# A macaron block (expert feed-forward, attention, expert feed-forward): ranking parts of 12 and 20 row tiles, scatters two at a time, output stored in two parts

## The chip, the cores and the metric

The kernel runs on one core of a Trainium2 chip. The metric is the device time of one execution in microseconds (us). Within a core there are five engines with a queue of their own each: PE (TensorE, matmuls), DVE (VectorE), ACT (ScalarE), POOL (GpSimd) and SP (SyncE, which only issues DMAs here). They wait for one another through semaphores, and each works through its own queue strictly in order.

## The reference

Sixteen sequences of 256 tokens, 128 numbers each, in float32. Three residual steps follow one another; `_ffn` and `_attn` have their own weights once, and both feed-forward steps use the same ones.

```python
x = x + 0.5 * ffn(layernorm(x))
x = x + attn(layernorm(x))
x = x + 0.5 * ffn(layernorm(x))

# ffn: top-1 of 8 experts
probs = softmax(xt @ Wr + br); gate = max(probs); idx = argmax(probs)
y = (relu(xt @ W1[idx] + b1[idx]) @ W2[idx] + b2[idx]) * gate      # 128 -> 512 -> 128
# attn: 16 heads of 64, q and k rotated, softmax(q k^T / 8) v, then @ Wo (1024 -> 128)
```

## The kernel before, in words

**Tiles.** The 4096 tokens are 32 row tiles of 128 tokens. `X` holds them in SBUF throughout; `XN` holds the normalised rows, and later the rows that come back from the experts.

**An expert feed-forward** has four stages. (1) Ranking: DVE measures and normalises the row tiles (`row_stats`, `aggregate`, `norm_stats`, `normalise`), PE turns them and multiplies by the router's weights (`turn_rows` L414, `logits` L432), DVE picks each token's expert and works out its place among the tokens of that expert (`route`: L589 to L678, with two small matmuls in between, `rank` L424 and L425). (2) Scatter: POOL writes each row tile with one indirect DMA (L878) into a DRAM buffer `grouped_x` that is sorted by expert, padded to groups of 128 rows of one expert. The buffer has been blanked by SP beforehand (L1423 for feed-forward 1, L1429 `blank_tokens` for feed-forward 2). (3) The multiplication loop over 48 groups, in rings of 4: SP loads a group (`XG`, L291), PE turns it (L335), DVE copies it (L797), ACT copies the expert's W1 (L483), PE multiplies by W1 (L358), DVE does the relu of even groups (L787) and ACT of odd ones (L492), PE multiplies by W2 (L374) two groups later, DVE adds b2 into `Y` (L808), and `Y` is stored. I call one turn of this loop a slot. (4) The rows come back: in feed-forward 1 SP stores `Y` to `grouped_y` (L296) and POOL gathers the row tiles with indirect DMAs (L915); in feed-forward 2 POOL scatters `Y` straight to `results` (L899) and SP loads them in order (L1464). DVE then adds them to `X` (`add_back`, L722).

**Parts.** Ranking and scatter are done in two parts, so that the first part's rows can be used early. In feed-forward 1 the parts are row tiles 0 to 15 and 16 to 31, and 24 groups each. DVE normalises both parts, then ranks both (`ffn_vector`). All engines begin the multiplication loop only when both parts are routed, since the expert numbers of all groups must be known to the loops (`s.routed` at `PARTS`). While the loop runs, POOL gathers the 16 row tiles of part 0 as soon as groups 0 to 23 are stored, and DVE adds them back in the last 16 slots: a hardware loop (`Fori`) of two passes of 4 slots waits for row tiles 0 to 7, a second of one pass waits for row tiles 8 to 15; then come the layer-norm numbers of row tiles 0 to 11 (`norm_stats`, L538 to L547, with a square root on ACT, L440, in the middle), and then the last 4 slots with row tiles 12 to 15.

**Attention** follows: 16 sequences (batches), each of 8 slots for a pair of heads. In a slot DVE multiplies by cosine and sine (L1203, L1204), SP moves rows of 32 partitions with four DMAs (the swap, L1412), POOL adds (L1369); that is done three slots ahead of the scores (L978). POOL also spreads the reciprocals (L1374), which PE turns (L995). The row tiles 16 to 31 of feed-forward 1 still come back here: POOL gathers two in each slot of batch 0, and DVE adds four back in each of batches 1 to 4 (`dve_rest`, two in each of slots 0 and 1), after a single wait for all 16 ahead of batch 1.

**Feed-forward 2** has parts of 24 and 8 row tiles, and of 32 and 16 groups. The first part is ranked and scattered within attention. The second is ranked by DVE within the slots of the multiplication loop (`route_late`), and its 8 scatters stand in POOL's queue one behind each of the `results` scatters of groups 18 to 25. SP loads group 32 when all of them have landed. At the end SP loads the results of 24 row tiles when 32 groups are stored, those of the last 8 when all are, and only then begins with the eight stores of the output.

Of the kernel before, what the change touches and what calls it, by code (L numbers as in the profile page):

```python
# [18 lines left out]
F32 = mybir.dt.float32  # L19
# [7 lines left out]
P = 128  # L27
# [7 lines left out]
NGP = PT + EXPERTS  # L35
NG = PARTS * NGP
# [50 lines left out]
def macaron_kernel(nc, x, wq, wk, wv, wo, wr, br, w1, b1, w2, b2, consts, out):  # L87
# [8 lines left out]
    grouped_y = [nc.dram_tensor(f"grouped_y{k}", [NGP * P, D], F32).ap() for k in range(PARTS)]  # L96
    results = nc.dram_tensor("results", [(TILES + NG) * P, D], F32).ap()

    with ExitStack() as ctx:
# [44 lines left out]
        Y = sb("Y", [P, RING, D])  # L144
# [33 lines left out]
        zero_fill = sem("zero_fill")  # L178
# [23 lines left out]
        def ffn_sems(n):  # L202
# [22 lines left out]
            s.y_stored = [sem(f"f{n}_y_stored{r}") for r in range(RING)]  # L225
# [44 lines left out]
        TOKENS = ((0, 16, 32), (0, 24, 32))  # L270
# [13 lines left out]
        def ffn_load_store(sp, s, n):  # L284
# [8 lines left out]
            def store(j):  # L293
                sp.wait_ge(s.y_out, j + 1)
                part, k = j // NGP, j % NGP
                sp.dma_start(grouped_y[part][k * P:(k + 1) * P, :], Y[:, j % RING, :]).then_inc(s.y_stored[j % RING], 16)  # L296

# [12 lines left out]
        def ffn_tensor(pe, s, n):  # L310
            if n == 0:
                for part in range(PARTS):
                    groups = range(TOKENS[0][part] // ROW, TOKENS[0][part + 1] // ROW)
                    for g in groups:
# [5 lines left out]
                        if g == 1:  # L320
                            for e in range(EXPERTS):
                                mm = pe.matmul(bank[(2, 7)[e // 4]][:, e % 4 * P:(e % 4 + 1) * P],
                                               Wr[:, e:e + 1].to_broadcast([P, P]), ident, start=True, stop=True)
                            mm.then_inc(wr_spread, 1)
# [3 lines left out]
                    rank(pe, s, 0, part, 3, 4, 0)  # L328

# [123 lines left out]
        def ffn_scalar(act, s, n):  # L453
            if n == 0:
                act_sqrt(act, of_part(0, 0), s.var_ready, 1, s.sqrt_ready)
                for g in range(TOKENS[0][1] // ROW):
                    turned_out(act, s, g)
                    if g == 1:
                        act.wait_ge(wr_spread, 1)
                        for k in range(2):  # L460
                            act.activation(Wr_all[:, k * 4 * P:(k + 1) * 4 * P], bank[(2, 7)[k]][:, :], ACT.Copy
                                           ).then_inc(wr_all_set, 1)
                act_sqrt(act, of_part(0, 1), s.var_ready, 2, s.sqrt_ready)
                exps(act, s, 0, 0)
# [65 lines left out]
            for r in range(RING):  # L530
                if n == 0 and r == 2:
                    act_sqrt(act, slice(0, PT - RING), ln2_var, 1, ln2_sqrt)
# [147 lines left out]
        def route(dve, s, part):  # L680
# [8 lines left out]
            route_gate(dve, s, 0, part)  # L689
# [844 lines left out]
```

## Time and profile before

| | us |
|---|---|
| median of 3 runs | 998.89 (997.22 to 1000.02) |
| the profiled execution, its own time | 995.51 |
| its span in the trace | 993.7 |
| PE busy | 890.2 (90%) |
| DVE busy | 692.0 (70%) |
| ACT busy | 602.2 (61%) |
| POOL busy | 361.7 (36%) |

The span is what the trace covers from the first to the last instruction; 1.8 us of the execution lie around it. A timeline row gives start, duration, engine, line, operation, output<-input, count, and in brackets how long the engine had been idle before it and what ended that. `SPq` and `DVEq` are the queues' own instructions, such as the issue of a DMA.

### The profile page before, as it was taken

To read this page: it belongs to the slowest core of one execution; us is meant where nothing else is said; L and a number is where in the kernel's file an instruction comes from. 1 tells how busy PE (TensorE), PEld (TensorE's weight loads), DVE (VectorE), ACT (ScalarE), POOL (GpSimd) and SP (SyncE) were. 2 spreads that over 40 slices of the span, in tenths; PEclk is the share of its full clock that TensorE was granted. 3 is DMA by queue.
4 is the path that set the end of the run, shared out by engine and by line. 5 is a ranking of instruction groups with operands and counts; after the bars stand their busy time and mean duration, and the time that the engine had idled before them with its cause. 6 is when DMAs were issued, how large, how long until landed. Compare 5 with 4: busy or idle time off the path is not lost.

```text
span 993.7 us, 22974 instructions
## 1 busy us (share of the span) xinstructions
PE 890.2 (90%) x6369; PEld 670.5 (67%) x6370; DVE 692.0 (70%) x1827; ACT 602.2 (61%) x1823; POOL 361.7 (36%) x406
## 2 busy tenths in 40 slices
PE   4549996889999999999999999999999999889793
PEld 3549986656666666666666666666666666579793
DVE  6636665747878678676766767767687898688454
ACT  2125653656666667767676677676677767656351
POOL 0375230662323232332332333232332377425642
PEclk9569998999999999999999999999999999999897
DMA  9962231322121212211212212212211132112235
GB/s 296 303 154 79 83 86 30 92 69 53 44 53 42 53 43 53 53 48 48 51 44 53 53 45 51 50 46 53 53 48 48 44 80 67 48 47 71 70 91 162
DMA packets 79548, 73.44 MB, mean 74 GB/s; under 512 B 13664, under 2 KB 57728, under 8 KB 79488
## 3 DMA queue, kind: packets, MB, share of 16 engines
q1 hardware_dynamic: 74880, 63.30, 24.9%
q0 software_dynamic: 4608, 9.46, 3.2%
q8 instruction: 22, 0.36, 0.2%
q14 instruction: 38, 0.31, 0.1%
HBM read 20.24 MB, written 18.92 MB: 39 GB/s over the span
## 4 chain that ended last, share of the span: by engine, by line
PE 70%; DVE 8%; issue 7%; POOL 5%; ACT 4%; DMA 4%; DVEq 1%; SPq 0%; ACTq 0%; POOLq 0%
PE bank L987 13%; PE bank L978 12%; PE bank L1005 12%; PE bank L961 8%; PE bank L358 6%; PE bank L374 6%; PE bank L1013 4%; PE bank L967 4%; PE bank L995 3%; POOL XN L915 2%; POOL grouped_x L878 2%; ACT E L1123 1%; DVE X L722 1%; POOL qk L1369 1%; ACT w_raw L1116 1%
## 5 line engine op out<-in xcount | busy, mean ns | idle before, releaser
L1369 POOL TENSOR_TENSOR qk<-qk,w_raw 128x512 f32<-128x512 f32 x128 | 163.4, 1277 | 462.0 <-DMA w_raw<-rot_w 461.9
L1123 ACT ACTIVATE E<-bank,negmax 128x256 f32<-128x256 f32 x512 | 238.6, 479 | 11.7 <-DVE negmax L1210 10.6
L1210 DVE TENSOR_REDUCE negmax<-bank 128x2 f32<-128x512 f32 x256 | 164.0, 682 | 64.2 <-PE bank L978 63.5
L987 PE MATMUL bank<-con,E 128*128 128x128 f32 x1024 | 164.4, 283 | 12.9 <-ACT ET L1116 1.6
L987 PEld LDWEIGHTS bank<-con,E 128*128 128x128 f32 x1024 | 107.2, 140 | 92.5 <-issue 92.1
L978 PE MATMUL bank<-qk 64*128 64x256 f32 x1024 | 145.2, 402 | 2.3 <-POOL qk L1369 2.3
L1203 DVE TENSOR_TENSOR qk<-bank,con 128x512 f32<-128x512 f32 x128 | 87.7, 686 | 82.5 <-PE bank L961 81.1
L978 PEld LDWEIGHTS bank<-qk 64*128 64x128 f32 x1024 | 88.1, 186 | 56.6 <-issue 37.1
L1116 ACT ACTIVATE ET<-bank 128x512 f32<-128x512 f32 x128 | 76.7, 599 | 77.6 <-PE bank L987 77.5
L1116 ACT ACTIVATE w_raw<-bank 128x512 f32<-128x512 f32 x128 | 76.8, 600 | 76.8 <-PE bank L987 75.4
L483 ACT ACTIVATE W_tile<-W 128x512 f32 x96 | 60.2, 629 | 103.9 <-PE bank L358 93.6
L358 PE MATMUL bank<-XT,W_tile 128*128 128x128 f32 x768 | 106.3, 283 | 10.4 <-DVE shared L787 9.7
L1123 ACT ACTIVATION_READ_ACCUMULATOR E<-bank,negmax 128x1 f32 x512 | 108.6, 212 | 0.0
L358 PEld LDWEIGHTS bank<-XT,W_tile 128*128 128x128 f32 x768 | 97.0, 198 | 13.2 <-issue 7.1
L374 PE MATMUL bank<-W,shared 128*128 x768 | 103.8, 280 | 0.4 <-DVE Y L808 0.3
L374 PEld LDWEIGHTS bank<-W,shared 128*128 128x128 f32 x768 | 95.4, 196 | 0.9 <-issue 0.8
L1204 DVE TENSOR_TENSOR rot_w<-bank,con 128x512 f32<-128x512 f32 x128 | 87.0, 679 | 0.0
L961 PE MATMUL bank<-xT_hi,w_hi 128*128 128x256 f32 x256 | 84.1, 329 | 1.7 <-DVE xT_lo L1194 0.9
L878 POOL DMA_INDIRECT grouped_x<-XN,place x64 | 65.3, 1021 | 54.8 <-DVE place L658 37.4
L1013 PE MATMUL bank<-shared,Wo 128*128 128x256 f32 x256 | 76.6, 381 | 0.3 <-DVE shared L1221 0.3
L961 PE MATMUL bank<-xT_lo,w_hi 128*128 128x256 f32 x256 | 72.7, 284 | 0.0
L961 PE MATMUL bank<-xT_hi,w_lo 128*128 128x256 f32 x256 | 71.8, 280 | 0.0
(125 smaller groups left out, 1431.5 us busy)
## 6 DMA issues: line engine op xcount, KB each, us to landing
w_raw<-rot_w SPq DMA_DIRECT2D x512, 64.0 KB
XG<-grouped_x SPq DMA_DIRECT2D x48, 64.5 KB
grouped_x<-blank SPq DMA_DIRECT2D x2, 1536.0 KB, 11.1
XG<-grouped_x SPq DMA_DIRECT2D x48, 64.0 KB, 1.9
grouped_y<-Y SPq DMA_DIRECT2D x48, 64.0 KB, 1.5
grouped_x<-blank SPq DMA_DIRECT2D x1, 2064.0 KB, 20.6
X<-in_x SPq DMA_DIRECT2D x4, 512.0 KB, 7.2
W<-in_w SPq DMA_DIRECT2D x1, 2048.0 KB, 13.6
```

The lines of the kernel that those rows point to most:

```text
L358: mm = pe.matmul(bank[1 + p][:, c * P:(c + 1) * P], W1_tile[:, p, c * P:(c + 1) * P], XT[:, p, :], start=True, stop=True)
L374: mm = pe.matmul(bank[5 + p][:, 0:D], HT[:, (r - 2) % RING, c, :], W2[:, bass.ds(e2 * (FC * D) + c * D, D)], start=(c == 0), stop=(c == FC ...
L961: mm = pe.matmul(bank[P_BANK][:, kind * SEQ:(kind + 1) * SEQ], ws[:, 2 * kind + half, cols], xs[:, :], start=(a == 0), stop=(a == 2))
L978: mm = pe.matmul(bank[2 * p + x][:, t * SEQ:(t + 1) * SEQ], qk[rows, j, 0, t * P:(t + 1) * P], qk[rows, j, 1, :], start=True, stop=True)
L987: mm = pe.transpose(bank[T_BANK][:, kt * SEQ + t * P:kt * SEQ + (t + 1) * P], E[:, g % 2, x, t, kt * P:(kt + 1) * P], ident)
L1005: mm = pe.matmul(bank[PV_BANK][HEAD * x:HEAD * x + HEAD, 0:SEQ], V[:, half, kt, i * HEAD:(i + 1) * HEAD], ET[g % 2][:, x, kt * SEQ:(kt + 1 ...
L1013: mm = pe.matmul(bank[WO_BANK][:, 0:SEQ], Wo[:, g, :], OT[:, g, :], start=(g == 0), stop=(g == NP - 1))
L1116: act.activation(ET[g % 2][:, x, :], bank[T_BANK][:, :], ACT.Copy).then_inc(et_set, 1)
L1123: ins = act.activation(E[:, p, x, t, :], bank[2 * p + x][:, t * SEQ:(t + 1) * SEQ], ACT.Exp, bias=negmax[:, p, x, t:t + 1], accum_out=tota ...
L1203: dve.tensor_tensor(qk[:, j, :, :].rearrange("p k s -> p (k s)"), bank[P_BANK][:, :], cos_t, ALU.mult)
L1210: dve.tensor_reduce(negmax[:, p, x, :], bank[2 * p + x][:, :].rearrange("p (t s) -> p t s", t=QT), AX.X, ALU.max, negate=True).then_inc(ma ...
L1369: pool.tensor_tensor(pair, pair, w_raw[:, g % 2, :], ALU.add).then_inc(qk_set, 1)
```

## The change

1. **Feed-forward 1 in parts of 12 and 20 row tiles** (20 and 28 groups). DVE ranks part 0 before it normalises part 1; the gates of both parts are worked out last. The eight matmuls that spread the router's weights over all partitions go behind part 0's ranking on PE, and their two copies on ACT behind part 1's square root. Each part's blanking has its own semaphore. POOL gathers 12 row tiles in the loop and 20 in attention's batch 0, three a slot. DVE adds the 12 back in three unrolled passes of 4 slots, aggregates each tile's statistics four slots later, and the last 4 slots hold no add-back but the two halves of the layer-norm numbers. In attention five row tiles are added back in each of batches 1 to 4; batch 1 waits for row tiles 12 to 19 only, batch 2 for the rest.
2. **The blanking for feed-forward 2** is no longer issued at the start (two DMAs of 3.1 MB together) but as twelve of 4 groups each, one behind the swap of each of the first 12 slots of batches 1 and 2.
3. **Feed-forward 2**: the eight scatters of part 1 stand two by two behind the `results` scatters of groups 14 to 17; `Y` is a ring of 8 there.
4. **The end**: the six output stores of row tiles 0 to 23 stand ahead of the wait for all 48 groups.

```diff
-    GROUPS = ((0, 24, 48), (0, 32, 48))
+    GROUPS = ((0, 20, 48), (0, 32, 48))
+    EARLY_TILES = GROUPS[0][1] - EXPERTS
+    Y_RING = (RING, 2 * RING)
-        TOKENS = ((0, 16, 32), (0, 24, 32))
+        TOKENS = ((0, EARLY_TILES, 32), (0, 24, 32))
...
         def ffn_vector(dve, s, n):
             if n == 0:
+                row_stats(dve, 0)
+                aggregate(dve, tiles_of(0, 0))
+                norm_stats(dve, of_part(0, 0), s.var_ready, s.sqrt_ready, 1)
+                normalise(dve, s, tiles_of(0, 0))
+                row_stats(dve, 1)
+                route(dve, s, 0)
+                aggregate(dve, tiles_of(0, 1))
+                norm_stats(dve, of_part(0, 1), s.var_ready, s.sqrt_ready, 2)
+                normalise(dve, s, tiles_of(0, 1))
+                route(dve, s, 1)
                 for part in range(PARTS):
-                    row_stats(dve, part)
-                    aggregate(dve, tiles_of(0, part))
-                    norm_stats(dve, of_part(0, part), s.var_ready, s.sqrt_ready, part + 1)
-                    normalise(dve, s, tiles_of(0, part))
-                route(dve, s, 0)
-                route(dve, s, 1)
+                    route_gate(dve, s, 0, part)
...
             if n == 0:
-                back = NG // RING - PT // RING
-                half_back = back + PT // RING // 2
-                for first, end, groups in ((1, back, ()), (back, half_back, (0, 1)), (half_back, last, (2, 3))):
...
-                norm_stats(dve, slice(0, PT - RING), ln2_var, ln2_sqrt, 1)
+                back = last - EARLY_TILES // RING
+                with dve.Fori(1, back) as q:
+                    for r in range(RING):
+                        tile(q, r)
+                for q in range(back, last):
+                    for r in range(RING):
+                        tile(q, r)
+                        t = (q - back) * RING + r
+                        if r == 0:
+                            dve.wait_ge(s.gathered[t // ROW], 16 * ROW)
+                        add_back(dve, s, t)
+                        dve.wait_ge(s.added, t + 1)
+                        dve.bn_stats(stats[:, t, :], X[:, t, :]).then_inc(s.measured, 1)
+                        if q > back:
+                            dve.wait_ge(s.measured, t - RING + 1)
+                            aggregate(dve, range(t - RING, t - RING + 1))
                 for r in range(RING):
                     tile(last, r, ahead=r < RING - 1, more=r < 2)
-                    t = (last - back) * RING + r
-                    add_back(dve, s, t)
-                    dve.wait_ge(s.added, t + 1)
-                    dve.bn_stats(stats[:, t, :], X[:, t, :]).then_inc(s.measured, 1)
+                    if r == 0:
+                        dve.wait_ge(s.measured, EARLY_TILES)
+                        aggregate(dve, range(EARLY_TILES - RING, EARLY_TILES))
+                        norm_begin(dve, of_part(0, 0), ln2_var)
+                    if r == 2:
+                        norm_end(dve, of_part(0, 0), ln2_sqrt, 1)
...
-                    t = TOKENS[1][1] + k - 18
-                    if TOKENS[1][1] <= t < TILES:
+                    for t in range(TOKENS[1][1] + 2 * (k - 14), TOKENS[1][1] + 2 * (k - 14) + 2):
+                        if TOKENS[1][1] <= t < TILES:
...
-                    for k in range(2):
-                        gather(pool, ffn[0], PT + 2 * g + k)
+                    for t in range(EARLY_TILES + 3 * g, min(EARLY_TILES + 3 * g + 3, TILES)):
+                        gather(pool, ffn[0], t)
...
+        def blank_tokens(sp, k):
+            part = 0 if k < GROUPS[1][1] // FILL else 1
+            at = (k * FILL - GROUPS[1][part]) * P
+            sp.dma_start(grouped_x[1][part][at:at + FILL * P, :].rearrange("(n p) d -> p n d", p=P),
+                         blank[:, :].unsqueeze(1).to_broadcast([P, FILL, D + 1])).then_inc(token_fill, 16)
...
                     sp_swap(sp, b, g)
+                    k = NP * (b - 1) + g
+                    if 0 <= k < FILLS:
+                        blank_tokens(sp, k)
...
-            for g in range(TILES // ROW):
-                sp.wait_ge(ffn[1].added, ROW * (g + 1))
-                sp.dma_start(out_t[:, ROW * g:ROW * g + ROW, :], X[:, ROW * g:ROW * g + ROW, :]).then_inc(out_done, 16)
+                for g in groups:
+                    sp.wait_ge(ffn[1].added, ROW * (g + 1))
+                    sp.dma_start(out_t[:, ROW * g:ROW * g + ROW, :], X[:, ROW * g:ROW * g + ROW, :]).then_inc(out_done, 16)
```

The last hunk stands inside the loop over the two parts, behind the loads of `results`.

DVE at the start, between the first normalising and the first routing (`XN` are the normalised rows, `R` the router's numbers, `place` the destination rows). Before:

```order
L567 TENSOR_SCALAR XN<-X,mv,ln 128x128 x16
L557 BN_STATS stats<-X 128x6 x16
L562 BN_AGGR mv<-stats 128x2 x16
L538 TENSOR_SCALAR ln<-mv 128x16
L543 RECIPROCAL ln<-ln 128x16
```

and now:

```order
L570 TENSOR_SCALAR XN<-X,mv,ln 128x128 x12
L560 BN_STATS stats<-X 128x6 x20
L586 COPY b_col<-bank 128x32
L592 TENSOR_TENSOR R<-bank,br_all 128x96
L611 TENSOR_REDUCE small<-R 128x12
```

The routing of part 0 now follows its own normalising; the aggregation and normalising of part 1 stand behind it.

DVE at the end of feed-forward 1's loop, ahead of its last 4 slots (`mv` mean and variance, `ln` the layer-norm numbers, `XT` the turned group, `shared` the relu's output). Before:

```order
L844 BN_STATS stats<-X 128x6
L837 REGISTER_ALU
L837 COMPARE_AND_BRANCH
L562 BN_AGGR mv<-stats 128x2 x12
L538 TENSOR_SCALAR ln<-mv 128x12
L543 RECIPROCAL ln<-ln 128x12
L544 TENSOR_TENSOR ln<-ln 128x12
L545 TENSOR_TENSOR ln<-ln 128x12
L546 TENSOR_SCALAR ln<-ln 128x12
L547 RECIPROCAL ln<-ln 128x12
L797 COPY XT<-bank 128x128
L787 ISA
```

and now, from the first of the last 4 slots on:

```order
L818 TENSOR_TENSOR Y<-bank,b_all 128x128
L565 BN_AGGR mv<-stats 128x2 x4
L541 TENSOR_SCALAR ln<-mv 128x12
L804 COPY XT<-bank 128x128
L781 TENSOR_LOAD expert_of
L818 ISA
L818 TENSOR_TENSOR Y<-bank,b_all 128x128
L794 ISA
L794 TENSOR_SCALAR shared<-bank,b_col 128x128
```

The `RECIPROCAL` that needs ACT's square root now stands two slots behind the `TENSOR_SCALAR` that ACT waits for, not right behind it.

POOL in feed-forward 2's loop. Before:

```order
L899 DMA results<-Y,token 10240x128 x19
L878 DMA grouped_x<-XN,place 2048x129
L899 DMA results<-Y,token 10240x128
L878 DMA grouped_x<-XN,place 2048x129
L899 DMA results<-Y,token 10240x128
```

and now:

```order
L910 DMA results<-Y,token 10240x128 x15
L889 DMA grouped_x<-XN,place 2048x129 x2
L910 DMA results<-Y,token 10240x128
L889 DMA grouped_x<-XN,place 2048x129 x2
L910 DMA results<-Y,token 10240x128
```

The first scatter of part 1 stands behind 15 `results` scatters instead of 19, and the eighth behind 18 instead of 26.

## Rows read from the trace of the kernel before

**Rows 1.** The chain from the last scatter of part 0 to the first W1.
```profile
57.06 4.64 DMA grouped_x<-XN,place
...
64.67 2.05 PE bank L358 x8
```
**Rows 2.** Timeline of the ranking: start, duration, engine, line, operation [idle <- releaser].
```profile
13.50 4.19 DVE L567 TENSOR_SCALAR XN<-X,mv,ln 128x128 f32<-128x128 f32 x16
...
29.65 0.29 DVE L589 TENSOR_TENSOR R<-bank,br_all 128x128 f32<-128x128 f32 x1
...
37.36 0.17 DVE L658 CAST place<-small 128x16 uint32<-128x16 f32 x1
...
43.17 0.29 DVE L589 TENSOR_TENSOR R<-bank,br_all 128x128 f32<-128x128 f32 x1 [4.15 <-PE bank L432]
...
51.69 0.18 DVE L670 CAST expert_of<-expert_f 128x24 int32<-128x24 f32 x1
...
52.59 1.22 DVE L701 TENSOR_REDUCE wr_sum<-Wr_all 128x8 f32<-128x1024 f32 x1
```
**Rows 3.** Windows: PE, PEld, DVE, ACT, POOL busy (count), PEclk, DMA share, GB/s.
```profile
31.00:44.00 13.00, 11.25 (x52) 10.92 (x52) 6.82 (x27) 2.39 (x4) 4.96 (x5) 0.50 1.10 315
```
**Rows 4.** Timeline of PE in feed-forward 1's last 16 slots.
```profile
119.98 1.06 PE L358 MATMUL bank<-XT,W_tile 128*128 128x128 f32 x8
...
127.56 1.06 PE L358 MATMUL bank<-XT,W_tile 128*128 128x128 f32 x8
...
161.45 2.04 PE L358 MATMUL bank<-XT,W_tile 128*128 128x128 f32 x8 [5.44 <-DVE shared L787]
...
164.66 1.06 PE L358 MATMUL bank<-XT,W_tile 128*128 128x128 f32 x8
```
**Rows 5.** Timeline of DVE there.
```profile
146.95 1.13 DVE L787 TENSOR_SCALAR shared<-bank,b_col 128x128 f32<-128x128 f32 x4
...
150.25 1.12 DVE L787 TENSOR_SCALAR shared<-bank,b_col 128x128 f32<-128x128 f32 x4
...
158.35 0.23 DVE L543 RECIPROCAL ln<-ln 128x12 f32<-128x12 f32 x1 [3.77 <-ACT ln L440]
```
**Rows 6.** Timeline of batch 0 and the head of batch 1: POOL, then PE.
```profile
190.82 1.29 POOL L1369 TENSOR_TENSOR qk<-qk,w_raw 128x512 f32<-128x512 f32 x1
...
193.92 0.95 POOL L915 DMA_INDIRECT XN<-grouped_y,place  x1 [0.30 <-issue]
194.89 1.28 POOL L1369 TENSOR_TENSOR qk<-qk,w_raw 128x512 f32<-128x512 f32 x1
...
223.67 0.44 PE L995 MATMUL bank<-con,Y 128*128 128x128 f32 x2 [2.98 <-DVE shared L1221]
```
**Rows 7.** Timeline of feed-forward 2's loop: POOL, then PE.
```profile
909.78 0.97 POOL L899 DMA_INDIRECT results<-Y,token  x1 [1.06 <-DVE Y L808]
...
935.61 0.97 POOL L878 DMA_INDIRECT grouped_x<-XN,place  x1 [0.30 <-issue]
...
939.86 0.47 PE L335 MATMUL bank<-con,XG 128*128 128x128 f32 x1 [6.52 <-DMA XG<-grouped_x]
...
947.68 1.06 PE L358 MATMUL bank<-XT,W_tile 128*128 128x128 f32 x8
```
**Rows 8.** Timeline of the end: SP's stores, DVE's last wait.
```profile
983.62 6.98 SPq L1469 DMA_DIRECT2D out<-X  x8
985.57 2.19 DVE L722 SCALAR_TENSOR_TENSOR X<-XN,half_gate,X 128x128 f32<-128x128 f32 x8 [6.35 <-DMA XN<-results]
```
**Rows 9.** Timeline of batch 2, slot 0: an add-back beside POOL, and one alone.
```profile
266.84 1.19 DVE L722 SCALAR_TENSOR_TENSOR X<-XN,half_gate,X  x1
...
268.43 0.35 DVE L722 SCALAR_TENSOR_TENSOR X<-XN,half_gate,X  x1
...
266.60 1.27 POOL L1369 TENSOR_TENSOR qk<-qk,w_raw 128x512 f32<-128x512 f32 x1 [4.06 <-DMA w_raw<-rot_w]
```
**Rows 10.** SP's queue: the blanking for feed-forward 2.
```profile
35.84 13.71 SPq L1429 DMA_DIRECT2D grouped_x<-blank  x2
```

More of the change, by code:

```diff
@@ L177, in macaron_kernel @@
         const_set = sem("const_set")
-        zero_fill = sem("zero_fill")
+        zero_fill = [sem(f"zero_fill{k}") for k in range(PARTS)]
         w1_in = sem("w1_in")
@@ L224, in ffn_sems @@
             s.y_out = sem(f"f{n}_y_out")
[L225 removed]
+            s.y_stored = [sem(f"f{n}_y_stored{r}") for r in range(Y_RING[n])]
             s.gathered = [sem(f"f{n}_gathered{r}") for r in range(TILES // ROW)]
@@ L328, in ffn_tensor @@
                     rank(pe, s, 0, part, 3, 4, 0)
+                    if part == 0:
+                        for e in range(EXPERTS):
+                            mm = pe.matmul(bank[(2, 7)[e // 4]][:, e % 4 * P:(e % 4 + 1) * P],
+                                           Wr[:, e:e + 1].to_broadcast([P, P]), ident, start=True, stop=True)
+                        mm.then_inc(wr_spread, 1)
             def turn_x(j, r, q):
@@ L831, in multiply @@
             if n == 0:
-                back = NG // RING - PT // RING
-                half_back = back + PT // RING // 2
-                for first, end, groups in ((1, back, ()), (back, half_back, (0, 1)), (half_back, last, (2, 3))):
-                    for g in groups:
-                        dve.wait_ge(s.gathered[g], 16 * ROW)
-                    with dve.Fori(first, end) as q:
-                        for r in range(RING):
-                            tile(q, r)
-                            if groups:
-                                t = (q - back) * RING + r
-                                add_back(dve, s, t)
-                                dve.wait_ge(s.added, t + 1)
-                                dve.bn_stats(stats[:, bass.ds(t, 1), :].squeeze(1),
-                                             X[:, bass.ds(t, 1), :].squeeze(1)).then_inc(s.measured, 1)
@@ L893, in ffn_gpsimd @@
                 results_stored(pool, s, 0)
-                for t in range(PT):
+                for t in tiles_of(0, 0):
                     gather(pool, s, t)
@@ L1258, in dve_slot @@
                 dve_measure(dve, b - 1)
-            if rest and g < 2:
-                dve_rest(dve, b, 2 * g)
-                dve_rest(dve, b, 2 * g + 1)
+            if rest and g < 3:
+                for k in range(2 * g, min(2 * g + 2, 5)):
+                    dve_rest(dve, b, k)
             dve_dots(dve, b, g)
             if isinstance(b, int) and b == REST_AT - 1 and 3 <= g < 7:
-                wide = (TILES - PT + RING) // 4
-                at = PT - RING + wide * (g - 3)
+                wide = (TILES - EARLY_TILES) // 4
+                at = EARLY_TILES + wide * (g - 3)
                 if g == 3:
```

95 lines of the change are left out of this document (45 added, 50 removed).

## The prediction

> **What bounds the kernel now.** PE is busy for 90% of the span (the page's busy shares, in the table above), and the page's chain lies mostly on it, so what counts is where PE stands still or runs slowly. I went through PE's timeline stage by stage and asked at each gap who ended it. Most of attention has no gap worth naming. Five places have one, each of another cause:
>
> - *The start.* W1 of the first group begins at 64.67 us. Part 0's last scatter was issued at 57.06 and landed 4.64 us later [rows 1]. The scatters of row tiles follow one another every 0.97 + 0.30 = 1.27 us, as such a scatter still does later [rows 7], from the moment at which DVE has part 0's places, 37.53 [rows 2]. PE's work for part 1's ranking fills the window from 31 to 44 with 11.25 us, at a granted clock of 0.50, the level of 1.2 GHz [rows 3].
> - *The last slots of feed-forward 1.* PE's W1 matmuls come every (127.56 - 119.98) / 4 = 1.895 us before them. From 127.56 to the last one at 164.66 there are 14 steps, 37.1 us for 26.5 at that pace: 10.6 us are lost [rows 4]. One wait is 5.44 us of it; behind it DVE had waited 3.77 for ACT's square root [rows 4, 5]. The rest is the register work of DVE's looped add-backs, a wait for gathered rows, and the slower clock after the gap (2.04 us for eight matmuls instead of 1.06 [rows 4]).
> - *The border between batches 0 and 1.* PE idles for 2.98 us [rows 6], since DVE waits there for the last of 16 gathers.
> - *Feed-forward 2, group 32.* PE idles for 6.52 us; the eighth scatter of part 1 had been issued at 935.61 only [rows 7].
> - *The end.* The first output store is issued at 983.62 and the eight issues take 6.98 us [rows 8].
>
> **The change, part by part.** All times are those of the profiled execution.
>
> *Ranking, 12 row tiles first.* Normalising starts about 1.1 us earlier (four measurements and aggregations fewer), and 12 tiles take 12 x 4.19/16 = 3.1 us [rows 2]: done at 15.5. DVE then measures 20 tiles, to 19.7. PE's logits of three groups of four tiles I put at 21.3, now that the 16 matmul passes of the router's weights no longer stand between them. Routing to the places took 37.53 - 29.65 = 7.9 us [rows 2]; with 96 columns instead of 128 I take 7.2, so they are there at 28.5. Twelve scatters then need 0.3 + 11 x 1.27 + 4.64 and have landed at 47.4: group 0 is no longer what comes last. What comes last is part 1. DVE aggregates and normalises it from 29.3, and its first four rows are there at 33.7. Four groups took PE about (11.25 - 1.2) / 4 = 2.5 us each, the 1.2 for part 0's rank matmuls [rows 3]; five take 12.8 with the hand-overs and end at 46.6. Routing them took 51.87 - 43.17 = 8.7 us [rows 2]; at 160 columns 9.3, so all is routed at 56.0. Two gates now stand between that and the loop, 0.8 us each (one lies between the cast at 51.69 and the sum at 52.59), and the sum itself, 1.22 [rows 2]: DVE is free at 58.8, first W1 at 59.6. **Gain 5.1 us.** Full clock on PE would give up to 6 more. Routing in proportion to its columns would be 10.9 instead of 9.3, and five groups at 3 us would cost 2: 3.5 less.
>
> *Part 1's scatters*, 20 x 1.27 from 55.3 and 4.64 to land, are through at 85. SP wants to load group 20 when group 17 has been turned, near 88. Covered by 3 us; each one beyond would be paid.
>
> *The last slots of feed-forward 1.* Group 19 is stored four slots sooner than group 23 was, so the 12 gathers start near 104, 15 us ahead of the first add-back. In the pass that was straight already DVE took 150.25 - 146.95 = 3.3 us for a pair of slots [rows 5]; two single aggregations at about 0.2 make it 3.7, against 2 x 1.895 = 3.79 for PE. It just fits. The square root now has two slots between question and answer. **Gain 9.7 us** of the 10.6. Bounds: 5.5, if the unrolled slots are no faster than the looped ones were, and 10.6.
>
> *Batch 0.* POOL's slot is 194.89 - 190.82 = 4.07 us with two gathers; a third adds 0.95 + 0.30 [rows 6] and makes it 5.3, the size of PE's own slots. The additions stand three slots ahead of use, but the first reciprocals are used as soon as POOL has spread them, so I take 1.2 us once. The 2.98 are saved, because batch 1 waits only for rows gathered in POOL's first three slots. **Gain 1.8 us.** Bounds: four more gathers fully on the path, 4 x 1.25 = 5.0, leave -2.0; none leaves 3.0.
>
> *Five add-backs a batch.* Here an add-back that ran into POOL's addition took 1.19 us instead of 0.35 [rows 9]. The fifth goes into slot 2, in which DVE has idle time. I take 0.1 for it and 0.02 for its measurement, in four batches: **cost 0.5.** All four hit: 4 x 0.84 = 3.4.
>
> The Trainium skill ("SBUF — State Buffer", section "SBUF: two separate sides") gives a cause for such a row: GpSimd and a VectorE instruction with two SBUF inputs take a shared pair of ports under an exclusive lock, and the one that comes second is blocked for the whole instruction of the other. By that rule, the trace agrees, with 1.19 beside 0.35 us while POOL's addition ran from 266.60 to 267.87; if the fifth add-back meets one each time, the sum is 2.9 us smaller.
>
> *Twelve blanking DMAs.* Together they cost SP 13.71 us of issue [rows 10], 1.14 each, in slots of 4.7 us or more. A late swap has cover: POOL had idled 4.06 us before its addition [rows 9], and that addition is three slots ahead of its scores. Nothing taken; the cover is the lead of three slots, and without it each us of DMA would be paid twelve times. That they leave the start gives nothing either, since no load of weights comes last there.
>
> *Feed-forward 2.* POOL comes to the result of group 14 at 909.78 [rows 7]. Everything of part 1 is ready then: its last normalising stands ahead of this group's b2 add on DVE. Eleven instructions at 1.27 put the eighth scatter at 923.8, not 935.61. PE went on 939.86 - 935.61 = 4.25 us behind it; now group 32 is there at 928.0, and PE asks for it at 939.86 - 6.52 = 933.3 [rows 7]. POOL falls 8 x 1.27 - 3 x 0.63 = 8.3 us behind DVE, and `Y`'s ring of 8 holds 8 x 1.895 = 15.2. So the gap goes, and the slower clock after it: W1 of group 30 ended with the busy stretch at 933.3, 1.06 us after its start, and group 33's began at 947.68 [rows 7]. That is 15.4 us for 3 x 1.895 = 5.7. **Gain 9.7 us.** Bound below: 6.5, the gap alone.
>
> *The end.* The last issue ended at 983.62 + 6.98 = 990.6, and the span ends 3.1 us later, at 993.7. The last tiles were added by 985.57 + 2.19 = 987.8 [rows 8]. Now the last store goes out right behind that, 0.5 us of issue and the same 3.1: 991.4. The six others lie beside the last slots. **Gain 2.3 us**, between 1 and 4.
>
> Sum: 5.1 + 9.7 + 1.8 - 0.5 + 9.7 + 2.3 = **28.1 us**. The profiled execution of 995.5 would become 967.4. The median of the runs shown is 3.4 above it; I forecast the median, 998.9 - 28.1 = **970.8**. A measurement of this kernel can tell about 0.3%, or 3 us, from no change.
>
> **The rivals.**
>
> 1. *Thin margins give way.* POOL's slot of 5.3 us sets batch 0 (-2.0 instead of 1.8), and the unrolled slots stay as slow as the looped ones (5.5 instead of 9.7): gain 20.1, time 978.8. For it: 3.7 against 3.79. Against: three slots of lead, and the 3.3 measured.
> 2. *The ports.* Each fifth add-back meets POOL's addition: gain 25.2, time 973.7. For it: the row of 1.19. Against: it is a matter of phase, and the slot has idle time.
> 3. *PE ranks part 1 at the full clock.* Routing ends 6 us sooner, gain 34.1, time 964.8. For it: the router's weights keep PE at work a few us before. Against: it then idles some 5 us, and the row of such a stretch shows 0.50 [rows 3].
> 4. *The scatters do not come earlier*, because the places or the last rows of part 1 are late and POOL waits with the results queued behind. Gain 18.4, time 980.5. Against: the order on DVE.
> 5. *Slower than before*, by the blanking. It decides from the point at which a swap is later than its cover, which I put at 5 us of the three slots. If one blanking DMA held the swap behind it as long as all twelve took to issue, 13.71 us, each of 12 slots would lose 13.71 - 5 = 8.7: 104 us, less my 28, time 1075. Even 2.6 us beyond the cover would do to show as slower. Against: the 13.71 moved all 3.1 MB.
>
> **How the numbers follow.** My forecast 0.63 (gain 24 to 32), rival 1 0.14, rival 2 0.09, rival 3 0.08, rival 4 0.04, rival 5 0.02. The range of 963 to 981 takes in rivals 1 to 4 and leaves out rival 5 and sums in which several outer bounds fall together. Faster by over 0.3%: all but rival 5, less 0.01 for such sums, 0.97; within 0.3%: 0.01; slower: 0.02.
>
> **What would show it.** First W1 near 59.6, behind logits of part 1 at half clock. W1 matmuls every 1.9 us to the 48th, which begins near 150. POOL slots of 5.3 us in batch 0, and no gap of PE at batch 1. No gap at group 32, and granted clock 1.0 through feed-forward 2. Two output stores behind the last load. I am wrong if PE has gaps in batches 1 and 2 (the blanking), if W1 comes every 2.2 us in the unrolled slots, or if the first W1 isn't there before 62.

## The result and the profile after

The changed kernel takes 967.26 us (median of 4 runs, 966.93 to 967.7), the kernel before beside it 998.06 (4 runs, 995.6 to 1000.02): a ratio of 0.9685 with a 95% interval of 0.9667 to 0.9703, faster by 3.15%. The forecast was 970.8, within 963 to 981. The profiled executions differ by 995.51 - 966.93 = 28.6 us, the medians by 30.8; the profiled execution of before lies at the low end of its runs. The terms below are compared with the profiled pair.

The head of the page of the kernel after: span and busy times.

```profile
span 965.1 us, 22935 instructions
...
PE 890.8 (92%) x6369; PEld 671.8 (70%) x6370; DVE 690.0 (71%) x1827; ACT 602.1 (62%) x1823; POOL 363.0 (38%) x406
```

PE's busy time hardly changed (890.2 us before); what shrank is the time in which it stood still. The timeline of the start, DVE, PE, POOL and SP's queue (its duration is that of the issues together):

```profile
22.00 0.26 DVE L592 TENSOR_TENSOR R<-bank,br_all 128x96 f32<-128x96 f32 x1 [2.17 <-PE bank L436]
...
47.26 0.32 DVE L592 TENSOR_TENSOR R<-bank,br_all 128x160 f32<-128x160 f32 x1 [8.90 <-PE bank L436]
...
56.70 0.18 DVE L673 CAST expert_of<-expert_f 128x28 int32<-128x28 f32 x1
...
58.54 1.22 DVE L708 TENSOR_REDUCE wr_sum<-Wr_all 128x8 f32<-128x1024 f32 x1
...
15.98 1.72 PE L436 MATMUL bank<-Wr,XNT 128*128 128x8 f32 x8
...
34.48 1.97 PE L418 MATMUL bank<-con,XN 128*128 128x128 f32 x8 [5.91 <-DVE XN L570]
...
60.83 2.05 PE L362 MATMUL bank<-XT,W_tile 128*128 128x128 f32 x8 [3.21 <-DVE XT L804]
...
43.67 0.97 POOL L889 DMA_INDIRECT grouped_x<-XN,place  x1 [0.31 <-issue]
...
45.94 19.42 SPq L294 DMA_DIRECT2D XG<-grouped_x  x8
```

Read it from the bottom. The last of part 0's scatters is issued at 43.67 and SP loads the first group at 45.94, 2.27 us later, where it had been 4.64 [rows 1]. What comes last is now DVE: it waits 8.90 us for part 1's logits, routes from 47.26 to 56.88, has the gates and the sum behind it, and PE begins at 60.83 instead of 64.67.

The rows at 22.00 and 15.98 show something else. Part 0 is now ranked at the lower clock: eight logit matmuls take 1.72 us. In the kernel before the 16 passes of the router's weights stood between part 0's pieces, and behind them the same eight took 0.96:

```profile
21.91 0.96 PE L432 MATMUL bank<-Wr,XNT 128*128 128x8 f32 x8
```

The last W1 matmuls of feed-forward 1; then DVE, two b2 adds four pairs of slots apart and its first reciprocal behind ACT's square root, against [rows 4, 5]:

```profile
130.05 1.06 PE L362 MATMUL bank<-XT,W_tile 128*128 128x128 f32 x8
...
149.01 1.06 PE L362 MATMUL bank<-XT,W_tile 128*128 128x128 f32 x8
150.79 1.06 PE L362 MATMUL bank<-XT,W_tile 128*128 128x128 f32 x8
...
134.21 0.29 DVE L818 TENSOR_TENSOR Y<-bank,b_all 128x128 f32<-128x128 f32 x1 [0.37 <-PE bank L378]
...
150.05 0.29 DVE L818 TENSOR_TENSOR Y<-bank,b_all 128x128 f32<-128x128 f32 x1 [0.36 <-issue]
151.58 0.22 DVE L546 RECIPROCAL ln<-ln 128x12 f32<-128x12 f32 x1
```

From 130.05 to 149.01 are ten steps of 1.896 us: no slot is longer than the rest. DVE's pairs follow at (150.05 - 134.21) / 4 = 3.96 us, and the reciprocal waits for nothing. Batch 0, POOL and PE, against [rows 6]; then one add-back that ran into POOL's addition and, in slot 2 of batch 1, the fifth:

```profile
189.77 1.29 POOL L1386 TENSOR_TENSOR qk<-qk,w_raw 128x512 f32<-128x512 f32 x1
...
191.45 0.44 PE L1009 MATMUL bank<-con,Y 128*128 128x128 f32 x2 [0.23 <-POOL Y L1391]
...
195.08 1.28 POOL L1386 TENSOR_TENSOR qk<-qk,w_raw 128x512 f32<-128x512 f32 x1
...
203.46 0.95 POOL L927 DMA_INDIRECT XN<-grouped_y,place  x1 [0.30 <-issue]
...
208.10 1.18 DVE L729 SCALAR_TENSOR_TENSOR X<-XN,half_gate,X 128x128 f32<-128x128 f32 x1
...
219.63 0.34 DVE L729 SCALAR_TENSOR_TENSOR X<-XN,half_gate,X 128x128 f32<-128x128 f32 x1
```

POOL's slot is 195.08 - 189.77 = 5.31 us; PE waits for it once, for 0.23 us, and has no gap where batch 1 begins. The last of the 20 gathers is issued at 203.46. Feed-forward 2 and the end, against [rows 7, 8]:

```profile
893.58 0.97 POOL L910 DMA_INDIRECT results<-Y,token  x1 [1.06 <-DVE Y L818]
...
907.63 0.98 POOL L889 DMA_INDIRECT grouped_x<-XN,place  x1 [0.30 <-issue]
...
943.69 9.86 SPq L1491 DMA_DIRECT2D out<-X  x6
...
959.95 2.19 DVE L729 SCALAR_TENSOR_TENSOR X<-XN,half_gate,X 128x128 f32<-128x128 f32 x8 [6.39 <-DMA XN<-results]
961.12 1.43 SPq L1491 DMA_DIRECT2D out<-X  x2
```

The eighth scatter comes 14.05 us behind the result of group 14, where it was 25.83, and PE's timeline has no gap behind 893.25. Six output stores lie beside the last slots, two behind the last addition.

Stage by stage, from those marks (us):

| from | to | before | after | gain | forecast |
|---|---|---|---|---|---|
| start | first W1 | 64.67 | 60.83 | 3.84 | 5.1 |
| first W1 | 48th W1 | 99.99 | 89.96 | 10.03 | 9.7 |
| 48th W1 | first W1 of feed-forward 2 | 708.46 | 706.21 | 2.25 | 1.8 - 0.5 = 1.3 |
| first W1 of feed-forward 2 | issue of the last result | 107.23 | 97.70 | 9.53 | 9.7 |
| issue of the last result | end | 13.35 | 10.4 | 2.95 | 2.3 |
| sum | | | | 28.6 | 28.1 |

### The profile page after: what moved, and what is told of

Its sections match the earlier page's. It is cut to its first block, busy times and chain, and to the rows that moved or that the text cites. A ratio compares the mean times of both kernels' runs of the same rounds, so it can differ in the third digit from the quotient of the medians.

```text
span 965.1 us, 22935 instructions
## 1 busy us (share of the span) xinstructions
PE 890.8 (92%) x6369; PEld 671.8 (70%) x6370; DVE 690.0 (71%) x1827; ACT 602.1 (62%) x1823; POOL 363.0 (38%) x406
## 4 chain that ended last, share of the span: by engine, by line
PE 79%; DVE 8%; issue 4%; ACT 3%; POOL 2%; DMA 2%; DVEq 1%; SPq 0%; ACTq 0%; POOLq 0%
PE bank L1001 13%; PE bank L992 13%; PE bank L1019 13%; PE bank L975 8%; PE bank L362 8%; PE bank L378 7%; PE bank L1027 4%; PE bank L981 4%; PE bank L1009 3%; ACT E L1137 2%; PE bank L436 1%; PE bank L339 1%; ACT w_raw L1130 1%; DVE X L729 1%; DVE negmax L1224 1%
## 5 line engine op out<-in xcount | busy, mean ns | idle before, releaser
L378 PE MATMUL bank<-W,shared 128*128 x768 | 101.5, 276 | 0.1
L378 PEld LDWEIGHTS bank<-W,shared 128*128 128x128 f32 x768 | 93.2, 192 | 0.7 <-issue 0.5
```

The source lines that it names most:

```text
L378: mm = pe.matmul(bank[5 + p][:, 0:D], HT[:, (r - 2) % RING, c, :], W2[:, bass.ds(e2 * (FC * D) + c * D, D)], start=(c == 0), stop=(c == FC ...
```

## The experiments

Each is an edit to the changed kernel, but for two to the kernel before. Medians, with that of before on the same chip in brackets. Where a stage is given, it is between the same marks as above. The kernel before took 998.06 us beside the changed kernel and 997.91 to 999.83 beside these runs, so a difference of two medians is good to about 1 us; where it is small, the stages of the traces decide.

### What the start owes to the order, to the blanking, and to the split

The order of the ranking alone, in the kernel before with 16 and 16 row tiles:

```diff
-                for part in range(PARTS):
-                    row_stats(dve, part)
...
-                    normalise(dve, s, tiles_of(0, part))
-                route(dve, s, 0)
-                route(dve, s, 1)
+                normalise(dve, s, tiles_of(0, 0))
+                row_stats(dve, 1)
+                route(dve, s, 0)
...
+                normalise(dve, s, tiles_of(0, 1))
+                route(dve, s, 1)
```

> The kernel before (998.1 us), 16 and 16 row tiles, with the new order of the ranking alone: part 0 routed ahead of part 1's normalisation, router weights spread behind part 0's ranks, the gates last, a semaphore for each half of the zeroes. Theory: the order brings all of the gain at the start and somewhat more than the 12/20 split does, since part 1 has 16 tiles to normalise and route; first W1 near 60.0, so 998.1 - 4.6 = 993.5. The end of feed-forward 1 keeps its loss of 10 us. Rival: it is the split that lets the first group go early; then the first W1 stays at 63 to 65 and the time at 996 to 998.

Measured: 998.09 us (998.5), ratio 0.9994 (0.9985 to 1.0004). First W1 at 63.93. The rival stood, though not for its reason. The timeline of POOL and of SP's queue:

```profile
36.21 13.07 SPq L1432 DMA_DIRECT2D grouped_x<-blank  x2
...
53.16 1.01 POOL L881 DMA_INDIRECT grouped_x<-XN,place  x1 [0.31 <-issue]
...
60.70 8.97 SPq L291 DMA_DIRECT2D XG<-grouped_x  x9
```

The last scatter of part 0 is issued 3.9 us sooner than in the kernel before [rows 1], and yet SP gets to the load only 7.54 us behind it. The 3.1 MB of blanking stand ahead of it: from 52 to 56 us the busy share of the core's 16 DMA engines reads 1.18.

The same with the blanking moved as well:

```diff
-            blank_tokens(sp)
             ffn_load_store(sp, ffn[0], 0)
...
                     sp_swap(sp, b, g)
+                    k = NP * (b - 1) + g
+                    if 0 <= k < FILLS:
+                        blank_tokens(sp, k)
```

> The kernel before (998.5 us), 16 and 16 row tiles, with the new order of the ranking and with the twelve blanking DMAs in batches 1 and 2; the order alone gave nothing (0.9994 of the time before), and the changed kernel with the blanking at the start lost 3.8 us there. Theory: the two need one another: the 13 us of blanking on SP and on the DMA queues delay the scatters and the first loads as much as the old order did. Together: part 0's scatters land near 56.5, what comes last is the sum at 60.2, first W1 near 61.2, so 998.5 - 3.5 = 995. Rival: with 16 tiles scattered after 33.8 the last scatter still comes last, first W1 at 63 or later, 997 to 998.5.

Measured: 994.67 us (997.91), ratio 0.9966 (0.9954 to 0.9978). The same two rows, and PE:

```profile
53.06 1.01 POOL L881 DMA_INDIRECT grouped_x<-XN,place  x1 [0.30 <-issue]
...
55.36 12.23 SPq L291 DMA_DIRECT2D XG<-grouped_x  x9
...
61.21 2.04 PE L358 MATMUL bank<-XT,W_tile 128*128 128x128 f32 x8 [2.90 <-DVE XT L800]
```

With the scatter issued at the same moment, the load follows after 2.30 us; the DMA share from 52 to 56 us reads 0.15. The first W1 comes at the forecast 61.2. The reverse, the changed kernel with its blanking back at the start:

```diff
-                    k = NP * (b - 1) + g
-                    if 0 <= k < FILLS:
-                        blank_tokens(sp, k)
...
+            for k in range(FILLS):
+                blank_tokens(sp, k)
             ffn_load_store(sp, ffn[0], 0)
```

> The changed kernel (967.3 us) with its twelve blanking DMAs issued at the start again, behind the loads of the weights, and none in batches 1 and 2. Theory: they cost nothing in attention, since a swap has three slots of cover, and nothing at the start, since no load comes last there: 967.3 +- 0.7. Rival A: they delay swaps in attention, then this version is faster by more than 1 us. Rival B: at the start they hold back the scatters and the first loads of groups, then the first W1 comes later than at 60.83 and the time is 2 us or more longer.

Measured: 972.22 us (970.88 to 973.69, 5 runs; 999.83), 5.0 above the changed kernel. Rival B stood. SP's queue:

```profile
36.63 18.99 SPq L1436 DMA_DIRECT2D grouped_x<-blank  x12
55.66 9.32 SPq L294 DMA_DIRECT2D XG<-grouped_x  x6
```

Twelve issues take SP 18.99 us, so it asks for the first group only at 55.66, though the last of part 0's scatters had been issued at 43.62; that load then needs 7.91 us, and the first W1 is back at 64.6. This is not quite the old placement: the kernel before sent the same bytes in two issues of 13.71 us together [rows 10]. What holds the first group here is SP's own queue and then the load itself; in the run with the order alone it was the scatters in flight. So of the 3.84 us of the start, order and blanking together make 64.67 - 61.21 = 3.46 and the split the last 0.4. The order alone makes 0.74, and order and split with the blanking left at the start 0.05. The blanking moved under the old order was not run; an estimate from [rows 1], with 2.3 us in place of the 4.64, puts its first W1 near 62.3, so that it would not be worthless alone.

The Trainium skill ("Trainium Kernel Development and Optimization", section "Key Constraints") says that DMAs issued from SP, ACT and POOL run on the same 16 engines and interleave. The traces agree: part 0's last scatter was through in 2.30 us without SP's blanking in flight and in 7.54 us with it.

### The last slots of feed-forward 1

```diff
-                for r in range(RING):
-                    tile(last, r, ahead=r < RING - 1, more=r < 2)
-                    if r == 0:
...
-                        norm_begin(dve, of_part(0, 0), ln2_var)
-                    if r == 2:
-                        norm_end(dve, of_part(0, 0), ln2_sqrt, 1)
+                norm_stats(dve, of_part(0, 0), ln2_var, ln2_sqrt, 1)
+                for r in range(RING):
+                    tile(last, r, ahead=r < RING - 1, more=r < 2)
```

> The changed kernel with the whole normalisation statistics of part 0 (last aggregation, variance, wait for ACT's square root, reciprocals) ahead of the last four slots of feed-forward 1; the add-backs stay unrolled. Theory: DVE waits some 3.8 us for ACT again and PE has a gap of some 5 us with half clock behind it: 967.3 + 7 = 974 (972 to 976). Rival: the looped add-backs were what cost, then 967 to 969.

Measured: 975.07 us (998.5), 7.8 above the changed kernel. From the first W1 to the 48th it is 6.4 us more (96.40 against 89.96), and the 48th itself takes 1.91 us instead of 1.06. The theory stood: PE's gap is the old one, behind DVE's wait for the square root.

```profile
153.67 2.05 PE L362 MATMUL bank<-XT,W_tile 128*128 128x128 f32 x8 [5.04 <-DVE shared L794]
...
157.21 1.91 PE L362 MATMUL bank<-XT,W_tile 128*128 128x128 f32 x8
...
150.97 0.23 DVE L546 RECIPROCAL ln<-ln 128x12 f32<-128x12 f32 x1 [3.85 <-ACT ln L444]
```

The other half, add-backs in a loop again:

```diff
-                for q in range(back, last):
+                for g in range(EARLY_TILES // ROW):
+                    dve.wait_ge(s.gathered[g], 16 * ROW)
+                with dve.Fori(back, last) as q:
...
-                        if q > back:
-                            dve.wait_ge(s.measured, t - RING + 1)
-                            aggregate(dve, range(t - RING, t - RING + 1))
```

> The changed kernel with the twelve add-backs of feed-forward 1 in one looped pass of three (rows addressed by registers, all three groups of gathers waited for ahead of it, all aggregations at the end); the norm stays split. Theory: a looped slot pair takes DVE 4.2 to 4.4 us instead of 3.9, PE's W1 follow at 2.1 to 2.2 instead of 1.9, and twelve aggregations stand together in the last slots: 967.3 + 4 (969 to 974). Rival: the loop costs nothing and the norm's wait was all of it: 967.3 +- 1.

Measured: 970.11 us (998.5), 2.9 above the changed kernel; from the first W1 to the 48th it is 2.7 us more. The start and the end of four pairs of DVE's slots:

```profile
133.23 1.13 DVE L794 TENSOR_SCALAR shared<-bank,b_col 128x128 f32<-128x128 f32 x4
...
150.14 1.12 DVE L794 TENSOR_SCALAR shared<-bank,b_col 128x128 f32<-128x128 f32 x4
```

A looped pair takes DVE 16.91 / 4 = 4.23 us, above PE's 3.79, inside what was expected; unrolled it was 3.96, and PE kept its pace. The edit also moves the aggregations out of these slots, so that the looped pair is slower with less work in it. The two halves, 6.4 and 2.7, add up to 9.1 of the 10.03.

### The wait at the border of batch 1

```diff
-            for g in range(first_rest, first_rest + 2):
+            for g in range(first_rest, TILES // ROW):
                 dve.wait_ge(ffn[0].gathered[g], 16 * ROW)
             dve_batch(dve, 1, rest=True)
-            for g in range(first_rest + 2, TILES // ROW):
-                dve.wait_ge(ffn[0].gathered[g], 16 * ROW)
```

> The changed kernel with DVE waiting ahead of batch 1 for all 20 gathered rows instead of the first eight. Theory: that wait was the gap of 2.98 us at the border; POOL issues its last gather in slot 6 of 5.3 us each, so the gap comes back at 2 to 3 us: 967.3 + 2.5. Rival: the gathers end a slot sooner than before (three a slot, seven slots), so the wait ends on time and nothing changes: 967.3 +- 0.7.

Measured: 967.82 us (998.5), 0.6 above the changed kernel. The theory fell and the rival stood. POOL's last gather, and PE at the border:

```profile
202.97 0.95 POOL L927 DMA_INDIRECT XN<-grouped_y,place  x1 [0.30 <-issue]
...
207.66 0.44 PE L1009 MATMUL bank<-con,Y 128*128 128x128 f32 x2 [0.40 <-DVE shared L1235]
```

With three gathers a slot POOL issues the 20th at 202.97, a slot before the border, and PE's only gaps there are 0.40 and 0.15 us. The last gather of the kernel before was issued at 218.49, only 2.2 us ahead of the point where PE began to wait [rows 6]; here it is 4.3 us ahead. So the gap of 2.98 us was closed by packing the gathers, and the shorter wait is worth about half a us.

### Feed-forward 2

```diff
-                    for t in range(TOKENS[1][1] + 2 * (k - 14), TOKENS[1][1] + 2 * (k - 14) + 2):
+                    for t in range(TOKENS[1][1] + k - 18, TOKENS[1][1] + k - 18 + 1):
```

> The changed kernel with feed-forward 2's last eight scatters one at a time from group 18 on, as before; Y keeps eight rows. Theory: the time of the eighth scatter decides. It is issued near 935.6 - 16 = 919.6 again instead of 907.6, PE has its gap of some 6.5 us at group 32 and the slower clock behind it: 967.3 + 9.5 = 976.8. Rival: the longer ring of Y was the cure, because results waited for their slot: 967 to 969.

Measured: 976.07 us (975.89 to 976.2, 4 runs; 999.83), 8.8 above the changed kernel; 976.8 had been expected. From the first W1 of feed-forward 2 to the last result it is 8.3 us more. The gap is back:

```profile
920.28 0.96 POOL L889 DMA_INDIRECT grouped_x<-XN,place  x1 [0.30 <-issue]
...
924.43 0.48 PE L339 MATMUL bank<-con,XG 128*128 128x128 f32 x1 [6.33 <-DMA XG<-grouped_x]
```

The ring of Y alone:

```diff
-    Y_RING = (RING, 2 * RING)
+    Y_RING = (RING, RING)
```

> The changed kernel with Y at four rows in feed-forward 2; the scatters stay two at a time from group 14 on. Theory: POOL falls 8.3 us behind DVE, and a result needs some 2 us more to land, while four rows hold 4 x 1.895 = 7.6 us: DVE waits for a row of Y, PE stands some 3 us, and with a slow clock behind it the time is 2 to 6 us longer, 969 to 973. Rival: the ring does not matter, 967.3 +- 0.7.

Measured: 970.46 us (970.22 to 971.71, 5 runs; 999.83), 3.2 more. DVE's waits from 895 to 950, summed, with their count and the longest:

```profile
DVE Y L818 <- DMA results<-Y,token: 6.4, 4, 2.9
```

DVE waits four times for a row of Y to be stored, 6.4 us in all; 1.7 us of that reach PE as gaps of 0.65 and 1.05. The ratio to the kernel before, 0.9709 (0.9694 to 0.9725), still touches that of the changed kernel, so the size of the loss, some 2 to 4 us, is less sure than its cause. The early scatters make most of the gain; without the longer ring part of it is lost again.

### The end

```diff
-                for g in groups:
-                    sp.wait_ge(ffn[1].added, ROW * (g + 1))
...
+            for g in range(TILES // ROW):
+                sp.wait_ge(ffn[1].added, ROW * (g + 1))
```

> The changed kernel with all eight output stores behind the last load of results, as before. Theory: the span's tail goes back by what it gained, 2.95 us: 970.2 +- 0.7. Rival: the tail became shorter for another reason (the last results reach DVE sooner), 967.3 +- 0.7.

Measured: 970.95 us (970.79 to 972.35, 5 runs; 999.83), 3.7 more, at the upper edge of what the theory gave. In the trace the last stage is 13.2 us instead of 10.4, which is 2.8 of it. The stores, and DVE's last addition:

```profile
960.56 6.97 SPq L1491 DMA_DIRECT2D out<-X  x8
962.66 2.19 DVE L729 SCALAR_TENSOR_TENSOR X<-XN,half_gate,X 128x128 f32<-128x128 f32 x8 [7.04 <-DMA XN<-results]
```

### What the start still holds

The gates and the sum were on the path. They fit where DVE stands still:

```diff
-                route(dve, s, 1)
-                for part in range(PARTS):
-                    route_gate(dve, s, 0, part)
+                route_gate(dve, s, 0, 0)
                 dve.wait_ge(wr_all_set, 2)
                 link(dve, dve.tensor_reduce(wr_sum[:, :], ...
+                route(dve, s, 1)
...
             route_one_hot(dve, s, 0, part)
+            if part == 1:
+                route_gate(dve, s, 0, 1)
```

> The changed kernel with the ends of the routing put where DVE stands still: part 0's gate and the sum over the spread router weights ahead of part 1's routing (DVE idles 8.90 us there), part 1's gate ahead of its counts (DVE idles 1.53 us there). Theory: after expert_of at 56.7 only the copy of the first rows is left on DVE, so what comes last is ACT's copy of W1, 58.51 + 0.58; first W1 near 59.3 instead of 60.83, the time 1.5 us shorter, 965.8 +- 0.7. Rival: PE is not ready sooner or the gap only moves behind, 967.3 +- 0.7.

Measured: 966.02 us (965.21 to 966.92, 5 runs; 997.91), 1.2 less, and what comes last is ACT's copy:

```profile
59.23 2.08 PE L362 MATMUL bank<-XT,W_tile 128*128 128x128 f32 x8 [1.57 <-ACT W_tile L486]
```

The first W1 comes 1.6 us sooner; the intervals of the two kernels' ratios overlap, so the time alone would not show it.

Then PE's clock. It had stood still for 5.91 us ahead of part 1 and ranked it at 1.2 GHz. An edit fills that time with work whose result nobody reads:

```diff
                         mm.then_inc(wr_spread, 1)
+                        pe.wait_ge(b1_set, 1)
+                        for _ in range(16):
+                            pe.matmul(bank[5][:, 0:P], ident, ident, start=True, stop=True)
```

> The changed kernel with sixteen more matmuls of the identity into bank 5 behind the router weights' (their result is overwritten unread), which take PE from 28.6 up to the first rows of part 1 at 34.5. Theory: PE's durations are those of 1.2 GHz in both parts of the ranking, since it stands still between its pieces; kept at work it goes to 2.4 GHz, eight logit matmuls take 0.9 us instead of 1.7, part 1's routing starts up to 5 us sooner and the first W1 comes at 56 to 57: time 962 to 964. Rival: the clock stays where it was, and the sixteen end at 36.0, 1.5 us too late: 967.3 to 969.

Measured: 966.74 us (966.22 to 968.9, 5 runs; 997.91), no difference that can be told from noise. PE:

```profile
24.93 3.67 PE L330 MATMUL bank<-con,Wr 128*128 128x128 f32 x16
28.40 3.91 PE L335 MATMUL bank<-con 128*128 128x128 f32 x32
34.50 0.66 PE L421 MATMUL bank<-con,XN 128*128 128x128 f32 x4 [2.20 <-DVE XN L573]
...
38.55 1.72 PE L439 MATMUL bank<-Wr,XNT 128*128 128x8 f32 x8
```

That is half of an answer: the 32 passes of the filler took 0.122 us each where the router's took 0.229, so PE had gone to 2.4 GHz by then. They ended at 32.3; behind 2.20 us of idle time four passes still took 0.66 us, and then the logits take 1.72 us again. More filler and the early gates together:

```diff
-                        for _ in range(16):
+                        for _ in range(26):
```

> The changed kernel with the gates and the sum early, and with 26 matmuls of the identity behind the router weights' instead of 16. The sixteen ran at the full clock (3.91 us for 32 passes, where the router weights' sixteen passes took 3.67), ended at 32.3, and after 2.20 us of idle time PE ranked part 1 at 1.2 GHz as ever. 26 of them end near 34.7, so PE has no gap there. Theory: the clock that PE has when part 1's rows come decides; without the gap part 1 is ranked at 2.4 GHz, its routing starts near 42 instead of 47.2, the first W1 comes at 53.5 to 55, and the time is 960 to 962. Rival: the clock falls in the ranking all the same, because logits and turns leave gaps; then the first W1 stays at 58 to 59.5 and the time at 965 to 966.5.

Measured: 961.18 us (960.96 to 963.32, 5 runs; 999.63), ratio 0.9622 (0.9605 to 0.9638), 6.1 us less than the changed kernel and outside its interval. PE:

```profile
27.64 5.97 PE L335 MATMUL bank<-con 128*128 128x128 f32 x52
34.36 0.66 PE L421 MATMUL bank<-con,XN 128*128 128x128 f32 x4 [0.75 <-DVE XN L573]
...
38.37 0.96 PE L439 MATMUL bank<-Wr,XNT 128*128 128x8 f32 x8
...
54.41 2.08 PE L365 MATMUL bank<-XT,W_tile 128*128 128x128 f32 x8 [1.58 <-ACT W_tile L489]
```

With 0.75 us of idle time in place of 2.20 the logits of a group take 0.96 us instead of 1.72, routing starts at 42.41 instead of 47.26, and the first W1 comes at 54.41. Two things differ from the run with 16, the shorter idle time and a filler that is 2 us longer; which of them keeps the clock up was not separated. This version beats both kernels.

## Why the prediction was right, and where it was not

- **The median, 970.8 forecast, 967.26 measured.** The gain was only 0.5 us short. The other 3 us are the 3.4 that were added because the profiled execution of the kernel before lies that far below its median; that of the changed kernel lies 0.33 below.
- **The start, 5.1 forecast, 3.84 measured.** The chain was read rightly in its order: logits of part 1 at half clock, then routing, gates, sum, first W1. Each link was a little short. Routing ended at 56.88 instead of 56.0 (PE's logits 0.6 later, routing 9.6 us instead of 9.3), the sum at 59.76 instead of 58.8, and from there it took 1.07 us to W1 and not 0.8. The first of these began in part 0: its routing started at 22.00 and not at 21.3, as PE ranked it at the lower clock once the router's passes no longer stood in between, and the first rows of part 1 came 0.8 us late. All of it lies in the bound that the text gave, 3.5 less.
- **One step behind that number was wrong:** "That they leave the start gives nothing either, since no load of weights comes last there." I looked for loads of weights. What the blanking holds up are the scatters in flight and SP itself: with it at the start the changed kernel loses the 3.8 us again, and without it moved the new order gives 0.74. The 4.64 us that I gave a scatter to land were the price of it; freed of the blanking it takes 2.3. I booked under the order what order and blanking make together. The sum held because the change moves the blanking too, for another reason; that is luck.
- **The last slots, 9.7 and 10.03.** Right in mechanism and size; undone by halves, the split norm is worth 6.4 and the unrolled loop 2.7. The margin was thinner than thought: a pair of slots took DVE 3.96 us and not 3.7, more than PE's 3.79, and only the slack from earlier slots carried it over the four pairs with aggregations. Rival 1 was nearer than its chance of 0.14 said.
- **Batch 0, 1.8, and the five add-backs, -0.5: together 1.3 forecast, 2.25 measured.** POOL's slot is 5.31 us as forecast, and PE waited for it once, for 0.23. The way to the first use of a reciprocal became 0.7 us longer (1.2 forecast), the six slots from there to the border 2.9 shorter, and batches 1 to 4 took 0.1 longer. The reason given for the gain was wrong in part: not the wait for fewer rows but the 20 gathers in seven slots closed the gap. The fifth add-back took 0.34 us, the alone value [rows 9], and the 0.5 for it was too much.
- **The rule on the shared ports** (the Trainium skill, "SBUF — State Buffer", section "SBUF: two separate sides"), rival 2: the add-back at 208.10 started while POOL's addition ran and took 1.18 us, and the trace agrees with the rule there. The fifth met none in any of the four batches (0.34 or 0.35 us each), and the rival's further 2.9 us were not paid.
- **The blanking in attention, 0 forecast.** Taking it out of there made nothing faster: from the 48th W1 of feed-forward 1 to the first W1 of feed-forward 2 it was 707.1 us with the blanking at the start and 706.2 in the changed kernel. Rival 5 is excluded.
- **Feed-forward 2, 9.7 and 9.53.** The eighth scatter was put 14.0 us behind group 14's result and came 14.05 behind. With the scatters back at group 18, 8.8 us are lost. Rival 4 is excluded.
- **The end, 2.3 and 2.95.** The last addition had to wait as long as before, and the last stores were issued right behind it, as said; only the size was low, within its bounds.
- **Rival 3, PE at the full clock in part 1's ranking,** did not come to pass, for the reason given against it: PE's idle time ahead of it. With that time filled, and the gates early, the first W1 came 6.4 us sooner, of which the gates alone make 1.6: 4.8 for the clock, against the 6 that the rival had priced.

## What to carry to other kernels

Two things that delay the same load can hide one another: the new order without the moved blanking looked worthless (0.74 us, and 0.05 with the split), and with it 3.46 us were earned. So ask of a wait that ends last not only who released it but why that release took so long, and look at what else was on its queue and its DMA engines then. And before a filler is judged, read from the timeline whether it reaches up to the work that it is to speed up.

## What was not expected of the hardware

The granted clock of the opening stretch does not tell PE's speed. The windows of the kernel after in the ranking of part 0 and in that of part 1:

```profile
16.00:20.00 4.00, 4.00 (x21) 4.00 (x21) 3.79 (x20) 1.19 (x2) 0.00 (x0) 1.00 1.15 347
...
40.00:44.00 4.00, 4.00 (x21) 4.00 (x21) 0.00 (x0) 0.60 (x1) 3.08 (x4) 0.50 0.87 270
```

PEclk reads 1.00 and 0.50, yet as many matmuls of the same kinds fit in 4 us, and the eight logit matmuls take 1.72 us in both. In the run with the scatters back at group 18 the column reads 1.00 for the whole of 30 to 64 us, where the kernel after has 0.53, at the same durations. The durations are those of 1.2 GHz throughout. In the kernel before the column reads 1.00 from 20 to 24 us as well, and there the eight logit matmuls do take 0.96 us. The Trainium skill ("TensorE: Matmul & The Clock Gate", section "Seeing it yourself") warns that such clock events can be unreliable, and these rows agree. Read the clock from a matmul whose duration is known at both levels, here W1's 2.04 and 1.06 us.
